# Gathers bounded at the last real row, attention terms of empty places set by VectorE, with the prologue and the first norm reordered

## The diff under test

- Empty places get the index DUMMY (6272), and every gather of the loop carries a bound of DUMMY - 1, above which an index is passed over and nothing is written to its place. The addition that spread empty places over 128 rows becomes a cast, and one row is stored for empty places instead of 128.
- So that a passed-over place has an attention term of -1e30, VectorE writes this value over the attention columns of the buffer in each step, after they were read. GpSimd waits for this write before it gathers into the buffer again. Both buffers are zeroed once at first, the first by VectorE, the second by GpSimd.
- The addition of the bias to x (50 tiles of 128x256) goes from GpSimd in the prologue to VectorE in the loop, one tile every second step.
- In the prologue the blocks' bases are found two rounds earlier, and SyncE stores and loads them earlier and waits later for the stored node rows. At the loop's beginning places and windows are loaded ahead of attributes and flags and don't wait for memsets; GpSimd does the memset of the attributes' ones.
- In the first norm of the epilogue, the transposes use four PSUM tiles instead of two, and ScalarE copies a transposed tile two tiles after its norm instead of in pairs.

The diff, cut:

```diff
@@ -169,17 +169,15 @@
...
-def make_rows_of(nc, x, words, base, base_mod, t, ro, flags, item, last_ok, apart, row_id):
...
+def make_rows_of(nc, x, words, base, base_mod, t, ro, flags, item, last_ok):
...
-    x.link(nc.vector.scalar_tensor_tensor(apart, words.rearrange("p (r k) -> p k r", k=W), float(1 << VALID_AT),
-                                          row_id.unsqueeze(1).broadcast_to([P, W, P]), ALU.is_lt, ALU.mult))
     x.wait()
-    nc.vector.tensor_tensor(ro[:, 0:W, :], ro[:, 0:W, :].bitcast(I32), apart, ALU.add)
+    nc.vector.tensor_copy(ro[:, 0:W, :], ro[:, 0:W, :].bitcast(I32))
     nc.vector.tensor_scalar(ok, heads, float(1 << VALID_AT), None, ALU.is_ge)
     x.link(nc.vector.tensor_scalar(near, heads, SRC_BITS, P - 1, ALU.logical_shift_right, ALU.bitwise_and))
...
-        dummy = m.sb("no_node", [P, TABROW])
+        dummy = m.sb("no_node", [1, TABROW])
...
-            sp.dma_start(bias[:, :], a["gnn_bias"].partition_broadcast(P)).then_inc(s["bias_loaded"], 16)
+            sp.dma_start(keep["item_row"][:, 0:D], a["gnn_bias"].partition_broadcast(P)).then_inc(s["bias_loaded"], 16)
...
-            sp.dma_start(scr["rows"][DUMMY:DUMMY + P, :], dummy[:, :]).then_inc(s["dummy_stored"], 16)
...
+            sp.dma_start(scr["rows"][DUMMY:DUMMY + 1, :], dummy[:, :]).then_inc(s["dummy_stored"], 16)
+
+            def store(t, b, rows=slice(0, P)):
                 sp.wait_ge(s["rows_made"], t + 1)
                 to = block_of(scr["rows"].rearrange("(t p) n -> t p n", p=P), t)
-                sp.dma_start(to[:, :], out_rows[:, b, :]).then_inc(s_stored[b], 16)
+                sp.dma_start(to[rows, :], out_rows[rows, b, :]).then_inc(s_stored[b], 16)
 
             node_loop(nc.sync, lambda: None, lambda t, b, turn: store(t, b), NT - 1)
-            for b in range(NODE_RING):
-                sp.wait_ge(s_stored[b], 16 * len(range(b, NT - 1, NODE_RING)))
-
+            store(NT - 1, (NT - 1) % NODE_RING, slice(1, P))
+            sp.wait_ge(s["base_made"], 1)
+            sp.dma_start(scr["bases"].rearrange("(g p) -> p g", p=P), base_int[:, :], allow_slow_non_contiguous=True).then_inc(s["base_stored"], 16)
             sp.wait_ge(s["rows_out"], 1)
             store_table(nc, scr, 0, P, flags, small["place"], s["table_stored"])
             sp.wait_ge(s["attr_made"], 1)
             store_attrs(nc, scr, 0, P, parts, s["table_stored"])
 
-            sp.wait_ge(s["base_made"], 1)
-            sp.dma_start(scr["bases"].rearrange("(g p) -> p g", p=P), base_int[:, :], allow_slow_non_contiguous=True).then_inc(s["base_stored"], 16)
             sp.wait_ge(s["base_stored"], 16)
             sp.dma_start(keep["base_i"][:, :], scr["bases"][0:BLOCKS].rearrange("(o n) -> o n", o=1)).then_inc(s["base_loaded"], 16)
+            for b in range(NODE_RING):
+                sp.wait_ge(s_stored[b], 16 * len(range(b, NT, NODE_RING)))
             sp.wait_ge(s["base_loaded"], 16)
             sp.wait_ge(s["table_stored"], 48)
             sp.wait_ge(s["dummy_stored"], 32)
+            sp.wait_ge(s["bias_loaded"], 16)
...
-            pool.wait_ge(s["bias_loaded"], 16)
-            with nc.gpsimd.Fori(0, NT // 5) as i:
-                pool.wait_ge(s["xn_made"], i * 5 + 5)
-                for u in range(5):
-                    nc.gpsimd.tensor_tensor(at(x_all, i * 5 + u), at(x_all, i * 5 + u), bias[:, :], ALU.add)
...
+            def find_bases():
+
+                for g in range(1, GROUPS):
+                    dve.wait_ge(s_runs[g], 16 * HALVES)
+                for i, col in enumerate((0, REC - 1)):
...
-
-
-            for g in range(1, GROUPS):
...
-
-            make_rows_of(nc, x, held, base[:, 0:1], base_mod[:, 0:1], small, ro, flags, keep["item"][:, 0, 1:2], keep["last_ok"][:, 0:1],
-                         moved[:, :].bitcast(F32).rearrange("p (k r) -> p k r", k=W), keep["node_at"][:, :])
+                if j == WAY_BITS - 2:
+                    find_bases()
+
+
+            make_rows_of(nc, x, held, base[:, 0:1], base_mod[:, 0:1], small, ro, flags, keep["item"][:, 0, 1:2], keep["last_ok"][:, 0:1])
...
-            sp.wait_ge(s["ones_set"], 2)
             for k in range(RING):
-                load(straight(k))
+                load_places(straight(k))
+                load_windows(straight(k))
+                if k == 0:
+                    sp.wait_ge(s["ones_set"], 1)
+                    sp.wait_ge(s["zeros_set"], 1)
+                load_attr(straight(k))
+                load_flags(straight(k))
...
+                if q.s == 1:
+                    nc.gpsimd.memset(src[:, 1, :, :, :], 0.0).then_inc(s["set_up"], 1)
+                    pool.wait_ge(s["set_up"], 2)
+                    nc.gpsimd.memset(src[:, 1, :, :, D:ROW], -BIG).then_inc(s["set_up"], 1)
+                    pool.wait_ge(s["set_up"], 3)
+                if q.s == 0:
+                    pool.wait_ge(s["set_up"], 1)
+                if q.since(RING):
+                    pool.wait_ge(s["cleared"], q.prev().prev().s + 1)
                 for b in range(Q):
                     at_block = first * Q + b
                     if q.since(RING):
...
                     for k in range(W):
                         pool.indirect_dma_start(src[:, q.par, b, k, :], None, scr["rows"],
-                                                bass.IndirectOffsetOnAxis(ap=row_src[:, group % 2, k, at_block:at_block + 1], axis=0)
-                                                ).then_inc(s_src[q.par][b], 16)
+                                                bass.IndirectOffsetOnAxis(ap=row_src[:, group % 2, k, at_block:at_block + 1], axis=0),
+                                                bounds_check=DUMMY - 1, oob_is_err=False).then_inc(s_src[q.par][b], 16)
...
+            nc.gpsimd.memset(attrT[:, :, :, :], 1.0).then_inc(s["ones_set"], 1)
             steps(gather, last)
...
-            for k in range(RING):
-                make_hotT(straight(k))
+            make_hotT(straight(0))
             for b in range(Q):
                 move_near(straight(0), b)
+            make_hotT(straight(1))
             move_near(straight(1), 0)
...
                                         near[:, q.par, :, D + H:TABROW].unsqueeze(2).broadcast_to([P, Q, W, H]), ALU.add).then_inc(s["full"], 1)
+                nc.vector.memset(src[:, q.par, :, :, D:ROW], -BIG).then_inc(s["cleared"], 1)
...
+            def add_bias(t):
+
+                nc.vector.tensor_tensor(keep["x1"][:, t, :], keep["x1"][:, t, :], keep["item_row"][:, 0:D], ALU.add).then_inc(s["biased"], 1)
+
             def make_items():
 
+                dve.wait_ge(s["biased"], TILES)
...
-            nc.vector.memset(attrT[:, :, :, :], 1.0).then_inc(s["ones_set"], 1)
-            nc.vector.memset(flags[:, :, :], 0.0).then_inc(s["ones_set"], 1)
+            nc.vector.memset(flags[:, :, :], 0.0).then_inc(s["zeros_set"], 1)
             nc.vector.memset(head_flags[:, 0:1], -BIG)
-            dve.wait_ge(s["ones_set"], 2)
+            nc.vector.memset(src[:, 0, :, :, :], 0.0).then_inc(s["zeros_set"], 1)
+            dve.wait_ge(s["zeros_set"], 2)
+            nc.vector.memset(src[:, 0, :, :, D:ROW], -BIG).then_inc(s["set_up"], 1)
...
                     body(straight(RING + i * turn + u))
                     expand(i, u)
+                    if u % 2 and (i * turn + u) // 2 < TILES:
+                        add_bias((i * turn + u) // 2)
             for k in range(RING + (GROUPS - 1) * turn, STEPS - 2):
                 body(straight(k))
                 if k == RING + (GROUPS - 1) * turn:
+                    for tile in range((GROUPS - 1) * turn // 2, TILES):
+                        add_bias(tile)
...
+        p_turned = [*(one[:, :, :] for one in p_T), *(one[:, :].rearrange("p (i q) -> p i q", i=2) for one in p_y)]
...
-                if t > 1:
-                    pe.wait_ge(s["x2T_moved"], t - 1)
+                if t >= len(p_turned):
+                    pe.wait_ge(s["x2T_moved"], t + 1 - len(p_turned))
                 for i in range(2):
-                    last = nc.tensor.transpose(p_T[b][:, i, :], moe[:, t, i * P:(i + 1) * P], keep["ident"][:, :])
+                    last = nc.tensor.transpose(p_turned[b][:, i, :], moe[:, t, i * P:(i + 1) * P], keep["ident"][:, :])
...
+            pe.wait_ge(s["x2T_moved"], TILES)
...
-                nc.scalar.copy(to, p_T[b][:, :, 0:cols]).then_inc(s["x2T_moved"], 1)
+                nc.scalar.copy(to, p_turned[b][:, :, 0:cols]).then_inc(s["x2T_moved"], 1)
...
-            def norm_group(lo, hi):
-                for t in range(lo, hi - 1, 2):
-                    for u in range(2):
-                        first_norm(t + u)
-                    for u in range(2):
-                        move(t + u, u)
+            ahead = 2
+
+            def norm_and_move(t):
+                first_norm(t)
+                if t >= ahead:
+                    move(t - ahead, (t - ahead) % len(p_turned))
...
-
-                norm_group(t0, t1 - 4)
```

(53 more changed lines are left out.)

## The computation

```python
h = (x @ W.T).reshape(n, H, D)                     # x: layer-normed
h_src, h_dst = h[src], h[dst]
alpha = einsum(h_src, a_src) + einsum(h_dst, a_dst)
alpha = alpha + sum(relu(edge_attr @ edge_W.T + edge_b) * h_dst, -1)
alpha = where(alpha >= 0, alpha, 0.2 * alpha)
attn = softmax of alpha over the edges of one dst
x = x + segment_sum(h_src * attn, dst) + bias
x = x + ffn(layernorm(x))   # router on the mean row, softmax, two experts of 8, gelu, layer norm
```

## Baseline

| what | value |
|---|---|
| median of 3 runs | 3012.0 us (3006.12 to 3012.02) |
| profiled execution, time and span | 3014.07 us, 3012.3 us |
| PE, DVE busy | 2253.7 us (75%), 2280.7 us (76%) |
| ACT, POOL busy | 1026.8 us (34%), 1907.7 us (63%) |
| prologue, up to the first gather of the loop | 188.6 us |
| edge loop, first to last issue of a gather | 188.6 to 2452.4 us |
| first norm of the epilogue, first to last transpose | 2565.5 to 2634.3 us |
| software DMA queue (the indirect DMAs) | 90000 packets, 262.14 MB, 31.9% of 16 engines |

### Its profile

One profiled execution on the slowest core, in us unless ns is written; L12 is line 12 of the kernel. 1 busy time (PEld: TensorE's weight loads), 2 busy tenths in 40 slices (PEclk: granted clock), 3 DMA queues, 4 the chain that ended last, 5 costly groups with the idle time before them and its releaser, 6 DMA issues. The chain is left out here.

```text
span 3012.3 us, 35755 instructions
## 1 busy us (share of the span) xinstructions
PE 2253.7 (75%) x8662; PEld 1533.9 (51%) x8662; DVE 2280.7 (76%) x3578; ACT 1026.8 (34%) x2822; POOL 1907.7 (63%) x2042
## 2 busy tenths in 40 slices
PE   0827778777778777777778777777777762879997
PEld 0604545544445445445455444444454441768886
DVE  7858898888888988888888989887887873612224
ACT  2703333333333333333333333333333320623332
POOL 2927777777777777777777777777777754371000
PEclk9957788888988988788888988888988885589998
DMA  8436666656666666566666666566666632110000
GB/s 261 173 103 176 177 189 179 178 172 201 191 189 179 182 190 183 171 180 203 186 189 181 185 185 189 163 187 199 185 189 177 182 120 67 46 32 14 20 19 33
DMA packets 240722, 468.64 MB, mean 156 GB/s; under 512 B 57466, under 2 KB 148268, under 8 KB 240288
## 3 DMA queue, kind: packets, MB, share of 16 engines
q0 software_dynamic: 90000, 262.14, 31.9%
q1 hardware_dynamic: 149696, 204.29, 21.3%
q10 hardware_dynamic: 848, 0.26, 0.0%
HBM read 379.04 MB, written 87.41 MB: 155 GB/s over the span
## 5 line engine op out<-in xcount | busy, mean ns | idle before, releaser
L1001 POOL DMA_INDIRECT src_in<-t_node_rows,row_src x1760 | 1684.5, 957 | 617.3 <-issue 491.3
L1062 PE MATMUL p_sum<-weighted,hot 128*128 128x264 f32 x3520 | 1105.4, 468 | 368.1 <-issue 245.9
L1062 PEld LDWEIGHTS p_sum<-weighted,hot 128*128 128x128 f32 x3520 | 778.6, 230 | 680.0 <-issue 347.0
L1216 DVE SCALAR_TENSOR_TENSOR prod<-p_enc,near 128x512 f32<-128x512 f32 x880 | 561.3, 678 | 96.1 <-ACT near L1142 94.2
L1266 DVE TENSOR_TENSOR weighted<-src_in,p_turn 128x1024 f32<-128x1024 f32 x440 | 534.0, 1214 | 100.8 <-PE p_turn L1051 65.1
L1220 DVE TENSOR_REDUCE dots<-prod 128x32 f32<-128x1024 f32 x440 | 536.8, 1220 | 15.2
L1163 ACT COPY sums<-p_sum 128x264 f32<-128x264 f32 x440 | 164.5, 374 | 742.4 <-PE p_sum L1062 737.0
L1041 PE MATMUL p_pick<-win,hotT 128*128 128x272 f32 x880 | 364.3, 500 | 11.5 <-ACT hotT L1133 7.9
L1142 ACT COPY near<-p_pick 128x272 f32<-128x272 f32 x440 | 169.8, 386 | 544.7 <-PE p_pick L1041 544.7
L1034 PE MATMUL p_enc<-expander,attrT 30*128 30x256 bf16 x1760 | 310.8, 302 | 0.3 <-DVE prod L1216 0.3
L1034 PEld LDWEIGHTS p_enc<-expander,attrT 30*128 30x128 bf16 x1760 | 175.3, 122 | 113.2 <-issue 74.9
(11 more groups left out here) (347 smaller groups left out, 1699.9 us busy)
## 6 DMA issues: line engine op xcount, KB each, us to landing
win<-t_node_rows SPq DMA_DIRECT2D x440, 136.0 KB, 3.1
t_block_sums<-sums SPq DMA_DIRECT2D x110, 528.0 KB
src_in<-t_node_rows,row_src POOLq DMA_INDIRECT x1760, 3.3
hotT<-t_block_places SPq DMA_DIRECT2D x110, 256.0 KB, 4.4
attrT<-t_block_attr SPq DMA_DIRECT2D x330, 36.0 KB
t_node_rows<-out_rows SPq DMA_DIRECT2D x49, 136.0 KB, 1.7
x<-in_x SPq DMA_DIRECT2D x4, 1536.0 KB, 26.0
out_x<-x SPq DMA_DIRECT2D x48, 128.0 KB
```

What stands on the lines that cost most here:

```text
L1001: pool.indirect_dma_start(src[:, q.par, b, k, :], None, scr["rows"], bass.IndirectOffsetOnAxis(ap=row_src[:, group % 2, k, at_block:at_blo ...
L1062: last = nc.tensor.matmul(p_sum[b % 2][:, 0:ROW], hot[:, q.par, b, :], weighted[:, b, k, :], start=(k == 0), stop=(k == W - 1))
L1216: nc.vector.scalar_tensor_tensor(prod[:, 2 * half:2 * half + 2, :], p_enc[(PAIRS * b + half) % len(p_enc)][:, :, :], 0.0, near[:, q.par, b ...
```

## Measured

The kernel now needs 1.5% more time.

| | before | after |
|---|---|---|
| median | 3011.94 us (10 runs) | 3057.08 us (3051.63 to 3058.41, 8 runs) |
| ratio to before | 1 | 1.0150 (95% interval 1.0138 to 1.0161) |
| span of the profiled execution | 3012.3 us | 3049.0 us |
| first gather of the loop | 188.6 us | 179.2 us |
| first scores of the loop | 219.7 us | 201.8 us |

A forecast was written before the change was run, and what follows sets the result against it. The prediction took GpSimd's issuing of 1760 gathers to set the edge loop's pace. It summed 3012 - 18 - 4 - 9 + 8, near 2989 us, and forecast 2987 us, range 2945 to 3065 us.

The forecast's parts named there:

- GpSimd's issue time of a gather: Edge loop: issue time of each gather expected to stay as it is, since the change removes only rows inside gathers.
- its strongest danger: Edge loop: bound makes each issue 0.05 us longer, 1760 add 88 us, about 3077 us; chance of slower 0.26.
- the likeliest case: Whole kernel: faster by over 0.2%, chance 0.68, with the gathers' issue time unchanged in the loop.
- the rest of the sum: Prologue 18 us, loop's beginning 4 us and first norm 9 us won, 8 us charged to the loop.
- VectorE's additions: Edge loop: clearing at most 0.3 us a step, bias about 0.2 us, mostly within VectorE's wait; 8 us charged.
- fewer rows: Edge loop: fewer gathered rows relieve only the DMA engines, which don't set the pace; no gain counted.
- The other way that the prediction had named to a faster kernel: Edge loop: a shorter issue, with one row in nine passed over, would help directly; no separate chance given.
- 18 us for its removal and the reordering: Prologue: rounds shrink from 6.55 to some 3.6 us; seven give about 20 us, counted as 18 us.
- 4 us for the loop's beginning: Loop's beginning: earlier loads of places and windows win 4 us more than zeroing the buffers costs.
- The first norm: Epilogue: deeper buffering removes TensorE's 0.32 us waits per pair of tiles, 8 us; 9 us with ends of groups.

## Review

### Why the prediction was wrong

**The main cause.** The prediction (2987 us, faster) said that GpSimd's issue time of a gather would stay as it was when the gathers were given a bound. It did not. A gather with a bound takes 998 ns of GpSimd at the median instead of 946, whatever its indices are, and GpSimd issues 1760 of them on the path that sets the end. The old kernel with nothing but a bound that no index reaches took 3088.8 us against 3011.6 us, 77 us more, of which 71.7 us lie in the loop by the traces. The changed kernel with its bound taken out took 2988.2 us; with a bound that is never reached put in, 3061.4 us, 73 us more. The changed kernel itself takes 3057.1 us. Writing the bound once into a register took 1759 instructions out of the program and left the gather at 998 ns and the time at 3056.5 us, so the longer time is in the gather itself. What GpSimd does in these 52 ns no run here shows.

**What the profile had shown.** That GpSimd was the limit was read rightly. 957 ns of work and about 0.3 us of gap in front of each gather, times 1760, filled 2176 of the loop's 2264 us, though the page gives GpSimd only 63% busy and VectorE 76%. The Trainium skill, "DMA: Bandwidth & Descriptors", section "SWDGE vs HWDGE vs iDMA", says that the descriptors of DMAs issued from GpSimd are generated in software on its own cores; the trace fits that, with 946 ns of GpSimd for each indirect DMA, though it doesn't show what GpSimd does in them. Here a change of the instruction enters the sum with 1760 as its factor: 0.01 us is 17.6 us. The prediction named this as its strongest danger, at 0.05 us and 3077 us, and the trace then gave 0.053 us. But it had no row for a gather with a bound and took the cost as zero for the likeliest case, with a chance of 0.26 for a slower kernel. That was the step that failed. The measured 3057 us lies inside the stated range of 2945 to 3065 us, but only because the range was wide enough to take in most of this danger; the forecast itself had the sign wrong.

**What the rest of the sum was worth.** Without the bound, and with everything else of the change, the kernel took 2988.2 us, where the sum had given 2989 (the forecast of 2987 is 2 us below the sum, with no term for them). That agreement is partly luck. In the traces the first gather came 12.3 us earlier, not 18, and VectorE's additions, charged at 8 us, cost nothing that shows; the two misses largely offset each other.

**Why 45 us and not 88 or 93.** The gathers hold GpSimd 93.1 us longer. With 8.0 us of longer gaps and 4.9 us of zeroing that makes 106 us; 49.4 us of it went into waits that GpSimd had had for VectorE's weighted rows and ScalarE's picked rows (89.0 us before, 39.6 us after), so the loop is 56.6 us longer. 9.4 us are given back by an earlier first gather and 10.5 us behind the loop, which leaves the 36.7 us between the two traces. The engine that set the pace became slower and so waited less for the others, and each of the added bounds cost less than 1760 times the difference: 77 and 73 us, where 92 us of work were added.

**Passing over rows brought next to nothing.** The prediction gave fewer rows no worth, since the DMA engines didn't set the pace, and that held. The gathers moved 27.4 MB less (234.73 instead of 262.14 MB), in the same 90000 packets. With the bound kept and every empty place gathered again, the kernel took 3061.4 us against 3057.1 us, 4.3 us, with intervals that overlap. The other way that the prediction had named to a faster kernel, a shorter issue when rows are passed over, is ruled out: the median is 998 ns with rows passed over and without.

**VectorE's additions.** The prediction charged 8 us for the clearing of the attention columns and the bias in the loop. They cost nothing that shows: without the bound but with both of them, the loop from its 17th to its last gather took 2234.6 us, against 2234.5 us before, and without the clearing as well the kernel was no faster (2991.9 against 2988.2 us). The clearing takes 165 ns and starts before the instruction ahead of it has ended, as the timeline of VectorE in the changed kernel shows (start, length):

```profile
1219.73 0.29 DVE L1241 TENSOR_TENSOR full<-raw,near 128x128 f32<-128x128 f32 x1
1220.00 0.17 DVE L1243 MEMSET src_in<- 128x128 f32 x1
1220.08 0.27 DVE L1246 SCALAR_TENSOR_TENSOR score<-full 128x128 f32<-128x128 f32 x1
```

**The prologue: the copies became faster as said, the gain was overrated.** The prediction said that GpSimd's addition of the bias slowed VectorE's predicated copies, and counted 18 us for its removal and the reordering, and 4 us for the loop's beginning. Three copies under a mask (COPY_PREDICATED) fell from 3.49 to 1.89 us, the round that holds them from 6.55 to 3.75 us (121.58 to 125.33), and VectorE was done with the prologue 26 us earlier. The timeline of the changed kernel:

```profile
121.58 1.89 DVE L167 COPY_PREDICATED work<-work 128x508 f32<-128x508 int32 x3
...
125.33 1.92 DVE L167 COPY_PREDICATED work<-work 128x510 f32<-128x510 int32 x3
...
147.91 0.69 DVE L712 TENSOR_TENSOR kept_planes<-kept_planes,work 128x512 int32<-128x512 int32 x1
...
148.87 0.50 SPq L367 DMA_DIRECT2D t_block_bases<-base_int  x1
149.41 9.09 SPq L120 DMA_DIRECT2D t_block_flags<-flags  x1
158.55 3.77 SPq L121 DMA_DIRECT2D t_block_places<-work  x1
162.37 0.43 SPq L127 DMA_DIRECT2D t_block_attr<-ids_in  x1
164.27 0.26 SPq L374 DMA_DIRECT2D base_i<-t_block_bases  x1
```

The same store and load of the bases, and VectorE's last instruction of the prologue, before:

```profile
163.93 0.61 SPq L377 DMA_DIRECT2D t_block_bases<-base_int  x1
...
174.04 0.69 DVE L719 TENSOR_TENSOR kept_planes<-kept_planes,work 128x512 int32<-128x512 int32 x1
175.50 0.24 SPq L379 DMA_DIRECT2D base_i<-t_block_bases  x1
```

And the store and load of the bases in the changed kernel without its bound:

```profile
149.99 0.43 SPq L368 DMA_DIRECT2D t_block_bases<-base_int  x1
...
162.10 0.23 SPq L375 DMA_DIRECT2D base_i<-t_block_bases  x1
```

VectorE's end moved from 174.7 to 148.6 us, but the load of the bases, which ends SyncE's part, only from 175.5 to 164.3 us. SyncE issues in order: the bases are ready on VectorE at 104.6 us, but their store is issued at 148.9 us, behind the stores of the node rows. The load must wait until this store has landed. It is issued 11.6 us after the store before the change, 12.1 us after it without the bound, and 15.4 us after it in the changed kernel, where SyncE spent 13 us of this on storing flags and places and waited only for the last 1.5 us. So the chain through SyncE took over from VectorE's, and the first gather came 9.4 us earlier, where 18 us had been forecast. From the first gather to the 17th the time fell from 29.3 to 25.5 us, by 3.8 us, where 4 us had been forecast: before the change GpSimd waited 9.6 us for ScalarE's picked rows after its fourth gather, which is gone, and the zeroing of the second buffer holds GpSimd for 4.9 us (199.8 to 204.7 us). So 13.2 us in all were won up to the 17th gather, and the term that was too large is the prologue's. How much of the 9.4 us is due to the moved bias and how much to the new order, no run here takes apart.

On the slowed copies the Trainium skill, "SBUF — State Buffer", section "Who interferes with whom", says that a VectorE instruction with two inputs in SBUF contends with a GpSimd instruction that reads SBUF. The trace agrees: the same copies take 3.49 us beside GpSimd's additions and 1.89 us without them.

**The first norm came out as forecast.** TensorE's waits of 0.32 us in every pair of tiles were to go, for 8 us, and 9 us were counted. These waits came to 8.4 us before. Now the transposes of a tile mostly follow those of the one ahead without a wait, 1.17 us apart instead of 1.41, two waits with 2.2 us are left, and the stage takes 59.1 instead of 68.8 us, 9.7 us less. What makes up the 3.5 us beyond the waits stays open, and so does which of the two edits there, more buffers or later copies, did it. TensorE in the changed kernel:

```profile
2615.94 0.67 PE L1717 MATMUL p_y<-ident,acc 128*128 128x128 f32 x2
2617.11 0.67 PE L1717 MATMUL p_T<-ident,acc 128*128 128x128 f32 x2
2618.29 0.67 PE L1717 MATMUL p_T<-ident,acc 128*128 128x128 f32 x2
```

### What to carry to other kernels

Where one engine issues small DMAs back to back on the path that sets the end, what an option adds to one instruction counts as often as the instruction runs: measure the instruction with the option, even with a bound that nothing reaches, before the rest of the change is built on it. Moving fewer bytes is worth little where bytes don't set the pace: here the bound cost 73 to 77 us, and the 27 MB less came with 4.3 us, with intervals that overlap. Split a mixed change: all the rest of it won 23 us by itself and hid part of the loss.

### What the hardware showed that was not expected

- An indirect gather of 128 rows took 946 ns of GpSimd at the median without a bound (949 ns in one kernel) and 998 ns with one, the same for a bound as a number or in a register, reached or not.
- Rows passed over by the bound still left 90000 packets in the queue, with 10% fewer bytes (234.73 against 262.14 MB).
- The store of the blocks' flags held SyncE's queue for 9.09 us in the changed kernel and for 9.17 us in the same kernel with its bound in a register. It took 0.65 us before the change, where it was issued after a pause, and 0.65 us as well in the three kernels with the new order that store 128 rows of zeros instead of one and leave out the store of the last node tile's 127 rows. Which of these two differences does it, no run here isolates.
